# Two output products of each token group moved from the scan into the next group's preparation, with another order of the output stores

## The chip, the cores and the metric

One Trainium2 chip, one of its cores, one launch of one program. The metric is the device time in microseconds (us), the median of several executions. Engines are named as the profile names them: PE (matrix products), DVE (vector), ACT (scalar functions), POOL (GpSimd), SP (issues DMAs).

## The reference

An input x of 4 sequences of 2048 tokens and 256 features goes through a layer norm; its result feeds an attention layer with a gated delta rule and a mixture of experts, and both are added to x. Only the attention is touched here:

```python
q = short_conv(x @ Wq, conv_q); k = short_conv(x @ Wk, conv_k); v = short_conv(x @ Wv, conv_v)
beta = sigmoid(x @ Wb); g = -exp(A_log) * softplus(x @ Wa + dt_bias)
def step(S, inp):                       # per token; q and k are normalised
    S = S * exp(g_t)
    u = (v_t - k_t . S) * beta_t
    S = S + outer(k_t, u)
    return S, q_t . S
o = o * rsqrt(mean(o * o) + eps) * norm_w * silu(x @ Wg)
return o @ Wo                           # 512 -> 256 features, the output product
...
x = x + attention(xn) + experts(xn)
```

There are 8 heads with keys of 128 and values of 64.

## The kernel before, in words

Three stages follow each other: norms and routing, the experts, the attention. The attention begins near 776 us and works in 16 groups. A group holds 128 tokens of each of the four sequences (four lanes of 32 partitions), cut in four chunks of 32 tokens, so that a chunk is 128 rows. The recurrence is solved chunk by chunk: inside a chunk by the inverse of a 32 x 32 triangular matrix, between chunks through the state S.

The order on each engine is written out by hand, in functions of the same names in the block of each engine: `scan(m, par, f)` walks the four chunks of group m and does on the side the first projections of group f = m + 1, and `after_keys(f, par, m)` behind it prepares the rest of group f. The engines meet in counting semaphores, by `wait(engine, name, count)`. The whole is unrolled.

What the change and the prediction touch:

- PE, `project` (L973): ten projections of 128 x 512 for a group, from the columns `xt` into PSUM. Each is followed by ACT (`tap3`, L1230), DVE (`taps`, L1392, with the closing sum L1398) and ACT again (`silu`, L1243): the short convolution. Projections 0 to 4 run in the scan of the group before, 5 to 9 in `after_keys`; 6 to 9 make the queries.
- PE, `norms` (L998), `read_keys` (L1056), `project_gate` (L987, the gate product, one per chunk), `keys` (L1016) and `queries` (L1026): small products; the gate of chunk 3 is the last reader of `xt`.
- SP, `load_columns` (L912): loads the next `xt`, once the last projection and the last gate product are through. `load_stats` (L919) follows it, and POOL's `decay_sums` (L1678) waits for those statistics. `load_rows` (L926) loads the rows of x into `xr`, four DMAs, once all stores of the group before have landed; `store` (L931) writes a finished chunk out, four DMAs.
- DVE, `invert` (L1463 to L1467): the triangular inverse, a chain of some 70 dependent steps; other DVE work of `after_keys` is fitted between its links by a generator, `others()`. Its last two steps are the scaling L1466 and the transpose L1467.
- PE, `solve` (L1079): needs that inverse and DVE's residual (L1484); ACT spreads its result (L1293), and L1095 adds it to the state.
- PE, `out` (L1127): the output product of one chunk, four matrix products of 128 x 256 in one PSUM bank, which the trace shows as eight entries. DVE adds it to `xr` (L1535). ACT's `turn` (L1300) copies the transposed rows into `oT`, of which there is one.

For every group, `out` of chunks 0 and 1 stands in chunks 2 and 3 of the scan, between the key read and the solve, and `out` of chunks 2 and 3 in `after_keys`.

Of the kernel before, what the change touches and what calls it, by code (L numbers as in the profile page):

```python
# [12 lines left out]
ALU = mybir.AluOpType  # L13
# [740 lines left out]
def attention(nc, keep, dims, loaded_params, NPARAM, xf, xnT_d, yg_d, stat_d, of):  # L754
# [11 lines left out]
    with ExitStack() as ctx:  # L766
# [4 lines left out]
        identb = sb("identb", [P, P], BF16); negb = sb("negb", [P, HU, CT], BF16)  # L771
# [4 lines left out]
        tails = sb("tails", [P, QKV, LANES, 3]); corr = sb("corr", [P, QKV, LANES, 3]); ctmp = sb("ctmp", [P, QKV, LANES, 3])  # L776
# [9 lines left out]
        passing = sb("passing", [P, 2, HV]); ks, osq = passing[:, 0], passing[:, 1]  # L786
# [3 lines left out]
        oT = sb("oT", [P, VC, P]); yb = sb("yb", [P, GROUP, 2, D]); xr = sb("xr", [P, GROUP, D])  # L790
# [101 lines left out]

        def units(cp):

            return slice(HU * cp, HU * cp + HU)
# [12 lines left out]
        def _(sp):  # L908
# [19 lines left out]
            def store(m, c):  # L928
                wait(sp, "fin_done", GROUP * m + c + 1)
                for l in range(LANES):  # L930
                    sp.dma_start(out_v[l, bass.ds(GROUP * m + c, 1)].rearrange("o t d -> (o t) d"), xr[lane_rows(l), c, :]).then_inc(out_stored[c % 2], 16)  # L931
# [18 lines left out]
        def _(pe):  # L950
# [25 lines left out]
            def project_gate(m, c):  # L976
                if c == 0:
                    wait(pe, "oT_done", GROUP * m)
                elif c == 1:
                    wait(pe, "fin_done", GROUP * m)  # L980
# [21 lines left out]
            def decays(m, cp):  # L1002
# [6 lines left out]
                MM(pB[:, 1, :], identb[:, :], negb[:, :, :], start=False, stop=True).then_inc(s["dexp_ready"], 1)  # L1009
# [73 lines left out]
            def apply_state(m, c, two):  # L1083
# [3 lines left out]
                if two == 0:  # L1087
                    wait(pe, "ktok_done", 2 * n + 2)
                    wait(pe, "fin_done", n - 1 if c else n)
# [31 lines left out]
            def out(m, c):  # L1121
                n = GROUP * m + c
                wait(pe, "oT_done", n + 1)
                wait(pe, "s_done", n + (2 if c + 1 < GROUP else 1))
                wait(pe, "fin_done", n)
                for j in range(VC):
                    last = MM(pE[:, 0:D], oT[:, j, :], wo[:, j, :], start=(j == 0), stop=(j == VC - 1))  # L1127
                last.then_inc(s["wo_ready"], 1)

            def after_keys(f, par, m):  # L1130
# [23 lines left out]
                project(f, 9)  # L1154
                norms(f, 1)
# [59 lines left out]
        def _(act):  # L1215
# [80 lines left out]
            def turn(m, c):  # L1296
                n = GROUP * m + c
                wait(act, "otr_ready", n + 1)
                wait(act, "wo_ready", n)
                A(oT[:, :, :], turned(c).rearrange("p (j n) -> p j n", j=VC), ACT.Copy).then_inc(s["oT_done"], 1)  # L1300
# [73 lines left out]
        def _(dve):  # L1374
# [4 lines left out]
            V.tensor_scalar(negb[:, :, :], bc(tri_q[:, :], 1, HU), -1.0, -NEG, ALU.add, ALU.mult).then_inc(masks, 1)  # L1379
# [151 lines left out]
            def out(m, c):  # L1531
                n = GROUP * m + c
                wait(dve, "acc2_done", n + 1)
                wait(dve, "wo_ready", n + 1)
                V.tensor_tensor(xr[:, c, :], pE[:, 0:D], xr[:, c, :], op=ALU.add).then_inc(s["fin_done"], 1)  # L1535

            def after_keys(f, par, m):
# [9 lines left out]
                def others():  # L1547
# [16 lines left out]
                    yield from taps(f, par, 9)  # L1564
                    read(f, par, 0)
# [11 lines left out]
            def scan(m, par, f):  # L1577
                more = f is not None
                for c in range(GROUP):
# [3 lines left out]
                    if c >= 2:  # L1583
                        out(m, c - 2)
# [185 lines left out]
```

## Time and profile before

| | |
|---|---|
| three runs | 2799.53, 2798.98, 2792.65 us; median 2798.98 |
| profiled execution | 2794.79 us; span of its instructions 2793.1 us; mean granted TensorE clock 0.956 |
| busy share of the span | PE 82%, DVE 73%, ACT 45%, POOL 41% |
| chain that ended last | PE 28%, DVE 19%, issue 14%, ACT 6%, POOL 3%, DMA 2% |

The span runs from the first to the last instruction of the profiled execution. Busy shares are means over three stages with different limits; the attention, some 2000 of the 2793 us, is read group by group instead. A group takes some 123 us. The chain of waits is followed back from the last instruction to what released each step; "issue" in it is time in which an engine waited for nothing that the profile shows. Matrix products of 32-bit numbers show as two entries each, so the counts behind the x in the trace are twice those of the program, and a few can be missing.

### The profile page before, as it was taken

The page shows a single profiled execution, that of the slowest core. Times are in us where ns is not written, and L with a number is a line of the kernel's source. Part 1 is how long each engine was busy: PE and PEld are TensorE (multiplying, and loading weights), DVE is VectorE, ACT ScalarE, POOL GpSimd, SP SyncE. Part 2 cuts the span into 40 slices and gives each one's busy share as a digit, 9 for nine tenths or more (in the row PEclk, how much of TensorE's full clock was granted, in tenths as well). Part 3 has the DMA queues.
Part 4 walks back from the last instruction along what each step waited for, and adds up shares of the span by engine and source line. Part 5 has one row for each costly group of instructions (what it writes and reads, how often), then busy time and mean ns, then how long its engine had stood idle before and what let it go on. Part 6 is the DMA issues. An engine that isn't in the chain of part 4 may idle for free.

```text
span 2793.1 us, 93096 instructions
## 1 busy us (share of the span) xinstructions
PE 2286.3 (82%) x36510; PEld 1662.7 (60%) x36542; DVE 2042.5 (73%) x3917; ACT 1254.6 (45%) x3095; POOL 1151.7 (41%) x1143
## 2 busy tenths in 40 slices
PE   4544999999967887889797887979788787978877
PEld 4543999999935564646455564645556464655546
DVE  6662232232258989798888889888888989889895
ACT  0001444434344554555555554555454455555453
POOL 3773444444432433425243342525243343524323
PEclk9997999999989999999999999999999999999998
DMA  5663222222210101010010101011010101101010
GB/s 171 206 234 123 72 72 72 73 72 70 68 36 15 30 16 37 6 38 20 24 32 14 30 16 38 9 35 32 14 30 16 38 6 38 32 13 31 15 29 10
DMA packets 105639, 135.01 MB, mean 48 GB/s; under 512 B 39360, under 2 KB 78816, under 8 KB 105056
## 3 DMA queue, kind: packets, MB, share of 16 engines
q0 software_dynamic: 23552, 61.38, 7.2%
q1 hardware_dynamic: 62448, 40.55, 5.6%
q10 hardware_dynamic: 19312, 28.33, 2.9%
q8 instruction: 254, 4.16, 0.6%
q14 instruction: 73, 0.60, 0.1%
HBM read 76.18 MB, written 54.00 MB: 47 GB/s over the span
## 4 chain that ended last, share of the span: by engine, by line
PE 28%; DVE 19%; issue 14%; ACT 6%; POOL 3%; DMA 2%; DVEq 0%; POOLq 0%; SPq 0%; ACTq 0%; PEldq 0%
DVE att_cv L1392 12%; PE att_psA L973 9%; PE att_psC L973 4%; PE att_psS L1127 4%; DMA att_xt<-xn_cols 2%; PE att_psS L1026 2%; PE att_psS L1095 2%; ACT att_W L1293 2%; PE att_psC L987 2%; ACT att_cv L1230 1%; PE att_psC L1056 1%; DVE att_vr L1425 1%; ACT att_t L1280 1%; PE att_psA L1016 1%; DVE att_cv L1398 1%
## 5 line engine op out<-in xcount | busy, mean ns | idle before, releaser
L1392 DVE SCALAR_TENSOR_TENSOR att_cv<-att_psA,att_cw,att_cv 128x508 f32<-128x508 f32 (+2 forms) x660 | 459.8, 734 | 46.4 <-ACT att_cv L1230 46.4
L973 PE MATMUL att_psA<-att_xt,att_wqkv 128*128 128x512 f32 x880 | 411.9, 612 | 67.8 <-DMA att_xt<-xn_cols 46.2
L1691 POOL TENSOR_TENSOR att_Sd<-att_S,att_mst 128x1024 f32<-128x1024 f32 x128 | 243.6, 1903 | 534.9 <-DVE att_S L1492 534.9
L973 PEld LDWEIGHTS att_psA<-att_xt,att_wqkv 128*128 128x128 f32 x880 | 161.2, 193 | 259.1 <-issue 188.8
L1095 PE MATMUL att_psS<-att_W,att_ktok 128*128 128x128 f32 x2048 | 257.9, 279 | 35.0 <-ACT att_W L1293 27.1
L1095 PEld LDWEIGHTS att_psS<-att_W,att_ktok 128*128 128x128 f32 x2048 | 242.1, 193 | 48.6 <-ACT att_W L1293 33.3
L734 PE MATMUL moe_psHT<-moe_xT,moe_w1s 128*128 128x128 f32 x2176 | 267.9, 277 | 0.0
L744 PE MATMUL moe_psY<-moe_w,moe_hT 128*128 x1088 | 257.2, 379 | 0.0
L734 PEld LDWEIGHTS moe_psHT<-moe_xT,moe_w1s 128*128 128x128 f32 x2176 | 256.6, 194 | 0.2
L701 DVE TENSOR_TENSOR moe_y<-moe_psY,moe_b2b 128x256 f32<-128x256 f32 x136 | 57.8, 425 | 271.0 <-PE moe_psY L744 271.0
L1678 POOL TENSOR_TENSOR att_qg<-tri_q,att_mst 128x512 f32<-128x512 f32 x32 | 33.4, 1042 | 537.1 <-DMA att_mst<-token_stats 528.2
L675 ACT ACTIVATE moe_hT<-moe_psHT,moe_b1T 128x128 f32<-128x128 f32 x544 | 155.5, 369 | 201.5 <-PE moe_psHT L734 201.5
L1392 DVE SCALAR_TENSOR_TENSOR att_cv<-att_psC,att_cw,att_cv 128x508 f32<-128x508 f32 (+2 forms) x300 | 212.5, 734 | 25.4 <-ACT att_cv L1230 25.4
L1293 ACT ACTIVATE att_W<-att_psC 32x512 f32<-32x512 f32 x256 | 150.5, 588 | 157.8 <-PE att_psC L1079 154.7
L744 PEld LDWEIGHTS moe_psY<-moe_w,moe_hT 128*128 128x128 f32 x1088 | 196.4, 190 | 21.1
L638 POOL DMA_DIRECT2D expert_out<-moe_y x136 | 105.4, 775 | 230.4 <-DVE moe_y L701 216.5
L1492 DVE TENSOR_TENSOR att_S<-att_psS,att_Sd 128x1024 f32<-128x1024 f32 x128 | 155.9, 1218 | 56.6 <-PE att_psS L1095 56.6
L973 PE MATMUL att_psC<-att_xt,att_wqkv 128*128 128x512 f32 x400 | 181.7, 597 | 6.5 <-DVE att_cv L1398 5.8
L693 DVE COPY moe_w1s<-moe_w 128x1024 f32 x136 | 94.4, 694 | 121.7 <-issue 109.3
L1228 ACT ACTIVATE att_tails<-att_psA 128x24 f32<-128x24 f32 x110 | 21.0, 191 | 322.1 <-PE att_psA L973 322.1
L1465 DVE TENSOR_TENSOR att_lanes<-att_lanes,att_lane_t 128x30 f32<-128x30 f32 (+14 forms) x480 | 157.7, 328 | 8.2
L632 POOL DMA_INDIRECT moe_xt<-xn_rows,moe_ids x136 | 132.5, 974 | 73.7 <-issue 40.4
(243 smaller groups left out, 4569.4 us busy)
## 6 DMA issues: line engine op xcount, KB each, us to landing
expert_out<-moe_y POOLq DMA_DIRECT2D x136, 128.0 KB, 2.0
route_x_in<-in_L_attn_x_dram SPq DMA_DIRECT2D x64, 128.0 KB
xn_rows<-route_xn ACTq DMA_DIRECT2D x16, 512.0 KB, 3.7
xn_cols<-route_xnT ACTq DMA_DIRECT2D x16, 512.0 KB, 3.1
moe_w<-in_L_ffn_W_dram ACTq DMA_DIRECT2D x2, 4096.0 KB, 24.2
att_xt<-xn_cols SPq DMA_DIRECT2D x16, 512.0 KB, 4.4
att_xr<-in_L_attn_x_dram SPq DMA_DIRECT2D x64, 128.0 KB
out_dram<-att_xr SPq DMA_DIRECT2D x256, 32.0 KB, 1.8
```

What stands on the lines that cost most here:

```text
L632: pool.indirect_dma_start(xt[:, par], None, xn_d[:, :], bass.IndirectOffsetOnAxis(ap=ids[:, par, 0:1], axis=0)).then_inc(x_loaded[par], 16)
L675: last = nc.scalar.activation(hT[:, par, c], psHT[par][:, c * P:(c + 1) * P], ACT.Relu, bias=b1T[:, bass.ds(e * HC + c, 1)])
L734: last = nc.tensor.matmul(psHT[par][:, c * P:(c + 1) * P], w1s[:, par, d, c * P:(c + 1) * P], xT[:, par, d], start=(d == 0), stop=(d == DC ...
L744: last = nc.tensor.matmul(psY[par][:, 0:D], hT[:, par, c], w2[:, bass.ds(e, 1), c].rearrange("p o n -> p (o n)"), start=(c == 0), stop=(c ...
L973: last = MM(pair_bank(m, j)[:, h, :], wqkv[:, c, (2 * j + h) * P:(2 * j + h + 1) * P], xt[:, c, :], start=(c == 0), stop=(c == DC - 1))
L1095: last = MM(pS[:, h // 4, 2 * DV * (h % 4):2 * DV * (h % 4) + 2 * DV], ktok[:, c % 2, h, :], W[:, h, 2 * two:2 * two + 2, :], start=True, ...
L1127: last = MM(pE[:, 0:D], oT[:, j, :], wo[:, j, :], start=(j == 0), stop=(j == VC - 1))
L1293: last = A(W[r, :, l, :], heads(pC[r, 0, :]), ACT.Copy)
L1392: V.scalar_tensor_tensor(out=late, in0=by_lane(src[:, h, :])[:, :, 0:LT - d], scalar=cw[:, 2 * j + h, TAPS - 1 - d:TAPS - d], in1=late, op ...
L1465: link(V.tensor_tensor(lanes[:, j + 1:32, 0:j], lanes[:, j + 1:32, 0:j], tmp, op=ALU.add))
L1492: V.tensor_tensor(new, pS[:, :, :].rearrange("p b (h l v) -> p (b h) l v", l=2, v=DV), old, op=ALU.add).then_inc(s["s_done" if two else "s ...
L1691: G.tensor_tensor(new, old, bc(mst[:, par, c, 4 + 2 * two:6 + 2 * two, :], 3, DV), op=ALU.mult).then_inc(s["sd_done" if two else "sd_half" ...
```

## The change

Of each group but the last, `out` of chunks 0 and 1 leaves the scan. It now stands in the `after_keys` that follows: on PE behind the last projection (9), ahead of the second norms; on DVE, as two adds, behind the last convolution sum, in the generator of the inversion. In the last group, which has no `after_keys`, both stand in chunk 3. The products of chunks 0 and 1 go into the two halves of PSUM bank 0 of `pB`, which the key transposes use, so PE waits there for ACT's last copy of those, and DVE waits for both products before the first add. `oT` becomes three buffers. The order of finished chunks of a group is 2, 3, 0, 1, and SP stores them so. Three things make room in SBUF: the mask `negb` is kept once and read 16 times by one product, `ks` and `osq` share a tile, `ctmp` is shorter. In the cut diff below, `out`, the lines behind `project(f, 9)` and those of the scan are PE's, the last piece is DVE's `others()`.

```diff
-        passing = sb("passing", [P, 2, HV]); ks, osq = passing[:, 0], passing[:, 1]
+        ks = sb("ks", [P, HV])[:, :]; osq = ks
-        oT = sb("oT", [P, VC, P]); yb = sb("yb", [P, GROUP, 2, D]); xr = sb("xr", [P, GROUP, D])
+        oT = sb("oT", [P, 3, VC, P]); yb = sb("yb", [P, GROUP, 2, D]); xr = sb("xr", [P, GROUP, D])
+        def out_bank(c):
+            return pE[:, 0:D] if c >= 2 else pB[:, 0, D * c:D * c + D]
+        def outs_made(m, c):
+            return GROUP * m + (c if m == NG - 1 else (c + 2) % GROUP) + 1
...
             def store(m, c):
-                wait(sp, "fin_done", GROUP * m + c + 1)
+                wait(sp, "fin_done", outs_made(m, c))
...
-                for c in range(GROUP):
+                for c in range(GROUP) if f is None else (2, 3, 0, 1):
                     store(m, c)
...
-                MM(pB[:, 1, :], identb[:, :], negb[:, :, :], start=False, stop=True).then_inc(s["dexp_ready"], 1)
+                MM(pB[:, 1, :], identb[:, :], bc(negb[:, :], 1, HU), start=False, stop=True).then_inc(s["dexp_ready"], 1)
...
             def out(m, c):
                 wait(pe, "oT_done", n + 1)
-                wait(pe, "s_done", n + (2 if c + 1 < GROUP else 1))
-                wait(pe, "fin_done", n)
+                if c >= 2:
+                    wait(pe, "s_done", GROUP * (m + 1))
+                    wait(pe, "fin_done", outs_made(m, c) - 1)
+                else:
+                    wait(pe, "ktok_done", 2 * GROUP * (m + 1) + (4 if m < NG - 1 else 0))
...
                 project(f, 9)
+                if m is not None:
+                    out(m, 0)
+                    out(m, 1)
                 norms(f, 1)
...
-                    if c >= 2:
-                        out(m, c - 2)
+                    if not more and c == 3:
+                        out(m, 0)
+                        out(m, 1)
...
                     yield from taps(f, par, 9)
+                    if m is not None:
+                        out(m, 0)
+                        yield
+                        out(m, 1)
+                        yield
                     read(f, par, 0)
```

On PE, the end of `after_keys`, from the last projection on; before:

```order
L973 MATMUL att_psA<-att_xt,att_wqkv 128x512 x4
L998 MATMUL att_psB<-att_sq,att_sel 32x128 x8
L1056 MATMUL att_psC<-att_S,att_kT 32x64 x32
L987 MATMUL att_psC<-att_wg,att_xt 32x512 x8
L998 MATMUL att_psB<-att_sq,att_sel 32x128 x8
L1026 MATMUL att_psS<-att_qT,att_kT 32x32 x128
```

and with the change:

```order
L981 MATMUL att_psA<-att_xt,att_wqkv 128x512 x4
L1139 MATMUL att_psB<-att_wo,att_oT 128x256 x8
L1006 MATMUL att_psB<-att_sq,att_sel 32x128 x8
L1064 MATMUL att_psC<-att_S,att_kT 32x64 x32
L995 MATMUL att_psC<-att_wg,att_xt 32x512 x8
L1006 MATMUL att_psB<-att_sq,att_sel 32x128 x8
L1034 MATMUL att_psS<-att_qT,att_kT 32x32 x128
```

Two output products, eight instructions, came in ahead of the norms, the first key read, a gate product and the query products.

On DVE, the same stage, from the closing sum of the last convolution on, between links of the inversion; before:

```order
L1398 TENSOR_TENSOR att_cv<-att_cv,att_corr 128x8x3
L1465 TENSOR_TENSOR att_lanes<-att_lanes,att_lane_t 128x16x15
L1477 TENSOR_TENSOR att_passing<-att_psC,att_mst 128x512
L1484 TENSOR_TENSOR att_R<-att_vr,att_passing 128x512
L1463 TENSOR_TENSOR att_lane_t<-att_lanes 128x240
```

and with the change:

```order
L1417 TENSOR_TENSOR att_cv<-att_cv,att_corr 128x8x3
L1484 TENSOR_TENSOR att_lanes<-att_lanes,att_lane_t 128x16x15
L1554 TENSOR_TENSOR att_xr<-att_psB,att_xr 128x256 x2
L1482 TENSOR_TENSOR att_lane_t<-att_lanes 128x240
L1496 TENSOR_TENSOR att_ks<-att_psC,att_mst 128x512
```

The two adds stand behind the first link after that sum; the scaled key read and the residual moved one link and two links on.

On PE, chunk 3 of a scan, from its projection to the query read; before:

```order
L973 MATMUL att_psA<-att_xt,att_wqkv 128x512 x4
L1056 MATMUL att_psC<-att_S,att_kT 32x64 x32
L1127 MATMUL att_psS<-att_wo,att_oT 128x256 x4
L1079 MATMUL att_psC<-att_R,att_Y 32x64 x32
L1067 MATMUL att_psC<-att_S,att_qT 32x64 x32
```

and with the change:

```order
L981 MATMUL att_psA<-att_xt,att_wqkv 128x512 x4
L1064 MATMUL att_psC<-att_S,att_kT 32x64 x32
L1087 MATMUL att_psC<-att_R,att_Y 32x64 x32
L1075 MATMUL att_psC<-att_S,att_qT 32x64 x32
```

The output product between the key read and the solve is gone; chunk 2 reads the same.

## Rows read from the trace of the kernel before

**Rows 1.** The chain that ended last, in order of time: start us, us, what.

```profile
1721.79 0.19 DVE att_cv L1398
...
1722.54 0.62 ACT att_qT L1243
...
1728.25 3.44 PE att_psC L987 x14
...
1731.75 4.16 DMA att_xt<-xn_cols
...
1735.95 3.71 PE att_psA L973 x8
```

**Rows 2.** Timeline of PE, 1709 to 1745: start, duration, [idle before, releaser].

```profile
1714.92 1.10 PE L1056 MATMUL att_psC<-att_S,att_kT 128*32 128x64 f32 x64 [0.74 <-DVE att_cv L1398]
1715.84 1.90 PE L987 MATMUL att_psC<-att_wg,att_xt 128*32 128x512 f32 x16
...
1723.21 3.41 PE L1026 MATMUL att_psS<-att_qT,att_kT 128*32 128x32 f32 x235 [5.03 <-ACT att_qT L1243]
...
1739.58 1.09 PE L1079 MATMUL att_psC<-att_R,att_Y 32*32 32x64 f32 x64
```

**Rows 3.** Table of stretches: length, busy of each engine, then PEclk, DMA, GB/s.

```profile
1702.00:1718.00 16.00, 13.43 (x163) 7.12 (x160) 15.46 (x34) 12.00 (x26) 0.00 (x0) 1.00 0.04 11
...
1722.00:1732.00 10.00, 7.36 (x272) 4.34 (x272) 9.28 (x24) 2.50 (x4) 0.00 (x0) 0.50 0.01 2
...
1804.00:1806.00 2.00, 2.00 (x7) 1.63 (x6) 1.90 (x3) 0.00 (x0) 0.00 (x0) 0.50 0.03 8
```

**Rows 4.** Timeline of PE, the key products of two groups.

```profile
1799.08 1.57 PE L1016 MATMUL att_psA<-att_kT 128*32 128x32 f32 x161
1802.99 1.05 PE L1016 MATMUL att_psA<-att_kT 128*32 128x32 f32 x95 [2.33 <-issue]
...
2048.64 2.39 PE L1016 MATMUL att_psA<-att_kT 128*32 128x32 f32 x256
```

**Rows 5.** Timeline of DVE, 1721 to 1746: the inversion's last two steps.

```profile
1734.52 1.22 DVE L1466 TENSOR_TENSOR att_lanes<-att_lanes,att_eps_lane 128x1024 f32<-128x1024 f32 x1
1735.78 1.98 DVE L1467 STREAM_TRANSPOSE att_Y<-att_lanes 128x1024 f32<-128x1024 f32 x1
```

**Rows 6.** Timelines of DVE and PE, first and last of 15: inversion's end, solve.

```profile
869.34 1.94 DVE L1467 STREAM_TRANSPOSE att_Y<-att_lanes 128x1024 f32<-128x1024 f32 x1
...
873.62 0.59 PE L1079 MATMUL att_psC<-att_R,att_Y 32*32 32x64 f32 x27
...
2599.27 1.98 DVE L1467 STREAM_TRANSPOSE att_Y<-att_lanes 128x1024 f32<-128x1024 f32 x1
...
2602.79 1.10 PE L1079 MATMUL att_psC<-att_R,att_Y 32*32 32x64 f32 x64
```

**Rows 7.** Timelines of DVE and PE, chunks 2 and 3 of a scan.

```profile
1769.37 1.41 DVE L1484 TENSOR_TENSOR att_R<-att_vr,att_passing 128x512 f32<-128x512 f32 x1
...
1785.24 0.69 DVE L1484 TENSOR_TENSOR att_R<-att_vr,att_passing 128x512 f32<-128x512 f32 x1
1786.48 0.43 DVE L1535 TENSOR_TENSOR att_xr<-att_psS,att_xr 128x256 f32<-128x256 f32 x1 [0.55 <-PE att_psS L1127]
...
1770.89 1.10 PE L1079 MATMUL att_psC<-att_R,att_Y 32*32 32x64 f32 x64 [0.38 <-issue]
...
1784.38 1.99 PE L1127 MATMUL att_psS<-att_wo,att_oT 128*128 128x256 f32 x8
1786.31 1.10 PE L1079 MATMUL att_psC<-att_R,att_Y 32*32 32x64 f32 x64
```

**Rows 8.** Timeline of SP's DMA issues, 1813 to 1820.

```profile
1813.72 1.72 SPq L931 DMA_DIRECT2D out_dram<-att_xr  x4
1817.10 1.77 SPq L926 DMA_DIRECT2D att_xr<-in_L_attn_x_dram  x4
```

**Rows 9.** View of the tile att_xt: its 16 column loads.

```profile
DMA to landing us min/median/max: 4.0/4.4/6.4
```

**Rows 10.** Timeline of POOL: the decay product in two places.

```profile
1737.54 1.04 POOL L1678 TENSOR_TENSOR att_qg<-tri_q,att_mst 128x512 f32<-128x512 f32 x1 [35.55 <-DMA att_mst<-token_stats]
...
1769.19 1.04 POOL L1678 TENSOR_TENSOR att_qg<-tri_q,att_mst 128x512 f32<-128x512 f32 x1
```

More of the change, by code:

```diff
@@ L770, in attention @@
         wqkv, wg, wo, cw, nw, params = (loaded_params[n] for n in ("wqkv", "wg", "wo", "cw", "nw", "loaded"))
-        identb = sb("identb", [P, P], BF16); negb = sb("negb", [P, HU, CT], BF16)
+        identb = sb("identb", [P, P], BF16); negb = sb("negb", [P, CT], BF16)
         half = sb("half", [P, U]); mhalf = sb("mhalf", [P, H])
@@ L775, in attention @@
         kT = sb("kT", [P, 2, H, GT]); qT = sb("qT", [P, H, GT]); vc = sb("vc", [P, VC, GT]); cv = sb("cv", [P, 2, 2, GT]); sq = sb("sq", [P, 2, GT])
-        tails = sb("tails", [P, QKV, LANES, 3]); corr = sb("corr", [P, QKV, LANES, 3]); ctmp = sb("ctmp", [P, QKV, LANES, 3])
+        tails = sb("tails", [P, QKV, LANES, 3]); corr = sb("corr", [P, QKV, LANES, 3]); ctmp = sb("ctmp", [P, QKV, LANES, 2])
         gate = sb("gate", [P, GROUP, HV])
@@ L979, in project_gate @@
                 elif c == 1:
-                    wait(pe, "fin_done", GROUP * m)
+                    wait(pe, "fin_done", GROUP * m - 2)
                 elif c == 2:
@@ L1088, in apply_state @@
                     wait(pe, "ktok_done", 2 * n + 2)
-                    wait(pe, "fin_done", n - 1 if c else n)
+                    if c == 0:
+                        wait(pe, "fin_done", n)
                     wait(pe, "s_done", n)
@@ L1123, in out @@
                 wait(pe, "oT_done", n + 1)
-                wait(pe, "s_done", n + (2 if c + 1 < GROUP else 1))
-                wait(pe, "fin_done", n)
+                if c >= 2:
[3 more added lines that the diff above has]
+                    wait(pe, "ktok_done", 2 * GROUP * (m + 1) + (4 if m < NG - 1 else 0))
                 for j in range(VC):
-                    last = MM(pE[:, 0:D], oT[:, j, :], wo[:, j, :], start=(j == 0), stop=(j == VC - 1))
+                    last = MM(out_bank(c), oT[:, min(c, 2), j, :], wo[:, j, :], start=(j == 0), stop=(j == VC - 1))
                 last.then_inc(s["wo_ready"], 1)
@@ L1298, in turn @@
                 wait(act, "otr_ready", n + 1)
-                wait(act, "wo_ready", n)
-                A(oT[:, :, :], turned(c).rearrange("p (j n) -> p j n", j=VC), ACT.Copy).then_inc(s["oT_done"], 1)
+                if c == 3:
+                    wait(act, "wo_ready", outs_made(m, 2))
+                else:
+                    wait(act, "wo_ready", outs_made(m - 1, 3 if c == 2 else c))
+                A(oT[:, min(c, 2), :, :], turned(c).rearrange("p (j n) -> p j n", j=VC), ACT.Copy).then_inc(s["oT_done"], 1)
             def after_keys(f, par, m):
@@ L1378, in _ @@
             V = nc.vector
-            V.tensor_scalar(negb[:, :, :], bc(tri_q[:, :], 1, HU), -1.0, -NEG, ALU.add, ALU.mult).then_inc(masks, 1)
+            V.tensor_scalar(negb[:, :], tri_q[:, :], -1.0, -NEG, ALU.add, ALU.mult).then_inc(masks, 1)
             V.tensor_scalar(wo[:, :, :], wo[:, :, :], nw[:, 0:1], DV ** 0.5, ALU.mult, ALU.mult).then_inc(masks, 1)
@@ L1533, in out @@
                 wait(dve, "acc2_done", n + 1)
-                wait(dve, "wo_ready", n + 1)
-                V.tensor_tensor(xr[:, c, :], pE[:, 0:D], xr[:, c, :], op=ALU.add).then_inc(s["fin_done"], 1)
+                wait(dve, "wo_ready", outs_made(m, max(c, 1)))
+                V.tensor_tensor(xr[:, c, :], out_bank(c), xr[:, c, :], op=ALU.add).then_inc(s["fin_done"], 1)
             def after_keys(f, par, m):
@@ L1582, in scan @@
                         residual(m, c)
-                    if c >= 2:
-                        out(m, c - 2)
+                    if not more and c == 3:
+                        out(m, 0)
+                        out(m, 1)
                     fill = taps(f, 1 - par, c) if more else iter(())
```

## The prediction, as it was put on record

> **What bounds the kernel now.** I read the chain of waits first, over the stretch between the last projection of a group's after-keys stage and the first solve of the next scan, because the change drops work there. The reader is to see in it one path without a branch [rows 1]: DVE ends the last convolution sum at 1721.97, ACT turns it into queries, PE multiplies them with the keys, PE makes the last gate product, SP's load of the next columns `xt` takes 4.16 us, and PE projects them. Only then does the solve come, at 1739.58 [rows 2]. The timeline of PE shows the second thing: PE stands idle for 5.03 us ahead of the query products [rows 2]. And the table of stretches shows what that costs: from 1722 to 1732 the granted clock is 0.50, the 1.2 GHz level, where 1702 to 1718 had 1.00, the 2.4 GHz level [rows 3]. At the low level the gate product takes from 1728.25 to 1731.69; the same sixteen entries take 1.90 us at the high one [rows 1, 2].
>
> The timeline of DVE says what is next in line. The inversion's last step L1467 ends at 1737.76 and the solve needs it too, so the column path is only 1.82 us longer than DVE's [rows 2, 5]. This stretch occurs 15 times, once for each of the first 15 scans that has a group behind it; in the first the two ends lie 2.34 us apart (871.28 and 873.62), in the last 1.54 us (2601.25 and 2602.79) [rows 6]. The mean of these three, **1.9 us**, is all that can be won before DVE binds.
>
> **Part by part.** *The two output products go into PE's idle gap.* Sixteen entries of L1127 are two products; one takes 1.99 us [rows 7], both some 3.9. They stand behind the last projection, so norms, first key read and third gate slide by that much, less the 0.74 us that the first key read waits today [rows 2]. The 5.03 us of idle shrink to about 1.9 us (5.03 - 3.9 + 0.74), and the query products start no later, since they wait for DVE's sum and ACT. ACT's squares wait for the moved norms and end late by 2 us, but ACT stood waiting for the same sum. Cost nothing; if that cover goes, 1 to 2 us a group.
>
> *The clock.* With the gap mostly filled I take the clock to stay at 1.00. The gate product then takes 1.9 instead of 3.44. For the query products there are two bounds from the key products, which are as many and as large: 2.39 us in one piece, or, with a pause that the profile puts down to issue (2.33 us), from 1799.08 to 1804.04 = 4.96 us [rows 4]. Today they take 1723.21 to 1728.25 = 5.04. I take the upper bound, as most key stages have the pause. So the gate product ends at 1723.2 + 4.96 + 1.9 = **1730.1** instead of 1731.7; ends of this term 1727.5 (no pause) and 1731.7 (the pause lets the clock fall as today).
>
> *SP's queue is moved past.* The two adds on DVE now end near 1722.7 and 1723.1. Behind them SP issues eight stores, 1.72 us for four [rows 8]: until 1726.2. The row load of the next group waits for the stores to land, 1817.10 less 1815.44 = 1.66 us after the last issue, and takes 1.77 us [rows 8]: until **1729.6**. Only then may SP issue the column load. Today all this lay by 1818.87, a hundred microseconds ahead of the next column load. So the columns are asked for at 1730.1, the later of the two, and land 4.2 us on at 1734.3; PE projects until 1738.0. Sharing the DMA engines with 512 KB of rows may add 0 to 2.2 us (the landing was 4.0 at best, 6.4 at worst [rows 9]); I take 0.4, hence 1738.4.
>
> *DVE.* Two adds of 0.43 us at most [rows 7] enter the inversion; they read PSUM and fill the gap behind a dependent step, so 0.6 to 0.85 us, taken as 0.7. L1467 ends at 1738.46. The solve starts then, level with the columns: 1.9 - 0.7 = **1.2 us earlier a group**, 15 x 1.2 = 18 us.
>
> *The scans.* In chunk 2 the product that goes is no gain: the solve waits for DVE's residual, 1.41 us long there and over at 1770.78. In chunk 3 the residual is over at 1785.93 and the solve starts only at 1786.31, behind the output product [rows 7]; where the residual binds, in chunk 2, the solve follows it by 0.11 us (1770.89). So it can start at 1786.04: 0.27 us each, 15 x 0.27 = 4 us. DVE's add goes out of the same place, where DVE then waits for PE anyway.
>
> *The decay product on POOL comes earlier.* The statistics are issued behind the columns, so POOL's L1678, at 1737.54 today [rows 10], comes at 1734.5 to 1736.5. In chunk 2 it ran from 1769.19 to 1770.23, and the residual that began at 1769.37 needed 1.41 us instead of 0.69 [rows 7, 10]. DVE's long step L1466 (1.22 us, two inputs from SBUF) will stand at 1735.2 to 1736.4. Where L1678 begins first, L1466 or a link ahead of it is late by up to 0.9 us; where it begins later, I take nothing as lost: the transpose behind, L1467, has one input. I take a third of the groups: 5 x 0.9 = 4.5 us lost. The page "SBUF — State Buffer", section "Who interferes with whom", of the Trainium skill says that a DVE instruction with two SBUF inputs and a GpSimd one that reads SBUF exclude each other for the whole instruction, and that the one issued first wins; by that rule alone the loss is 0 or the rest of 1.04 us in every group, between 0 and 15 us in all; the rows just named agree with it.
>
> *The rest.* The last scan has no group behind it: both products stand ahead of the solve of chunk 3, one having left chunk 2; PE waits for DVE there too, so the second product's 1.99 us cost 0 to 2, taken as 0.8 once. The broadcast mask, the shared scratch tile and the three transposed buffers add no wait: each was ordered already by DVE's own sequence, or its last reader is a group back.
>
> Sum: 18 + 4 - 4.5 - 0.8 = **16.7 us** off 2794.79, the profiled execution's time: 2778. The median of the runs is 2798.98, and the mean of these three and the profiled one is 2796.5, 1.7 above the profiled; I predict **2779**.
>
> **Rivals.** *POOL takes the gain.* L1678 meets DVE's closing steps in every group. For it: the expected starts overlap. Against: the columns' landing, with which it moves, varies from 4.0 to 6.4 us [rows 9]. Gain 1.2 - 0.9 + 0.27 = 0.6 a group, 9 us: **2788**.
>
> *The path doesn't shorten.* The clock falls all the same, since the shorter idle is followed closely by the issue pause: behind the pause of the key products, without any idle ahead, 1804 to 1806 stood at 0.50 [rows 3, 4]. Against: that fall covered few of the key stages, and here two products of dense work stand close ahead. Then the gate product ends as today, and only chunk 3 gains: 4 us, **2792**.
>
> *Slower, by SP's queue.* Columns that land after 1735.9, today's time, make every group longer. That needs SP free later by 2 us than I reckon, or a landing of 6.4. With issue at 1730.3 and that landing, 1736.7, the solve is at 1740.4: +0.8 - 0.27 = 0.5 a group, 8 us; with issue at 1731.8 it is +2.0, 30 us: 2804 to 2826, middle **2814**. For it: twelve issues and a wait for landings now stand directly ahead of the one load on the path. Against: the sum of their rows leaves 0.5 us, and the DVE bound another. The page "DMA: Bandwidth & Descriptors", section "Queues, rings and completion order", of the Trainium skill says that DMAs of one issuing engine share its rings and that each DMA engine takes descriptors in ring order; by it the columns begin behind the rows' 512 KB, which is this rival's landing; no row here shows the two together.
>
> **The numbers.** Forecast (2768 to 2785) 0.58; POOL 0.15; path unshortened 0.15; SP 0.12. A measurement of this kernel can tell about 0.3%, 8.4 us, from no change: that limit is 2790.6. Faster 0.58 and 0.12 of POOL's 0.15: 0.70; same 0.03 + 0.15 = 0.18; slower 0.12. The low end 2767 takes the gap of the widest groups (2.34), no POOL loss and a solve spread that no longer waits for the projection's eviction: 15 x 1.9 = 29 off 2796.5. The high end 2793 takes in the unshortened path; SP's rival and a rest below stay out.
>
> **What would show it.** Right: PE's idle ahead of the query products under 2.5 us; granted clock near 1.00 from 1722 to 1732's counterpart; SP's row load directly ahead of the column load; the solve led by L1467 rather than by the projection; no output product between key read and solve in chunks 2 and 3. Wrong: a clock of 0.50 in that stretch; a column load that SP issues later than 9.8 us behind the last convolution sum, or that lands later than 14; L1466 at 2 us.

## The result, and the profile after

| | median | runs | ratio to before, 95% interval |
|---|---|---|---|
| before | 2797.15 us | 2792.05 to 2799.95 | |
| changed | 2823.05 us | 2813.01 to 2826.67 | 1.0091 [1.0077, 1.0105] |

The changed kernel is 26 us slower, where 18 us less was forecast; the time lies above the range. Its profiled execution took 2823.8 us (span 2822.2), 29 us more than the profiled one of before. The mean granted clock is 0.954, where it was 0.956.

First the stretch that the prediction was about, in the same group as [rows 1, 2]. PE's timeline in the changed kernel (start, duration, [idle before, releaser]; L1139 output product, L1034 query products, L995 gate, L1006 norms, L981 projection, L1087 solve):

```profile
1721.48 3.62 PE L1139 MATMUL att_psB<-att_wo,att_oT 128*128 128x256 f32 x16
...
1731.25 2.42 PE L1034 MATMUL att_psS<-att_qT,att_kT 128*32 128x32 f32 x235 [2.53 <-ACT att_qT L1259]
1735.37 0.35 PE L1034 MATMUL att_psS<-att_qT,att_kT 128*32 128x32 f32 x19 [1.71 <-issue]
...
1735.59 1.89 PE L995 MATMUL att_psC<-att_wg,att_xt 128*32 128x512 f32 x14
...
1739.16 0.65 PE L1006 MATMUL att_psB<-att_sq,att_sel 128*32 128x128 f32 x16
1742.80 5.40 PE L981 MATMUL att_psA<-att_xt,att_wqkv 128*128 128x512 f32 x8 [3.00 <-DMA att_xt<-xn_cols]
1748.13 1.09 PE L1087 MATMUL att_psC<-att_R,att_Y 32*32 32x64 f32 x64
```

The table of stretches of the same place (length, busy time of PE, of its weight loads, of DVE, ACT and POOL, then PEclk, which is the granted clock, DMA share, GB/s):

```profile
1730.00:1735.00 5.00, 2.40 (x235) 2.22 (x236) 4.83 (x14) 2.22 (x3) 0.00 (x0) 1.00 0.18 48
...
1738.20:1742.80 4.60, 1.54 (x81) 1.30 (x81) 4.09 (x16) 1.75 (x8) 0.00 (x0) 1.00 0.75 203
1742.80:1748.20 5.40, 5.40 (x12) 2.08 (x16) 4.81 (x7) 0.00 (x0) 1.83 (x1) 0.68 0.01 3
```

SP's DMA issues there (L939 stores, L934 rows, L920 columns), and DVE's steps (L1554 the two moved additions, L1485 and L1486 the inversion's end):

```profile
1730.72 4.11 SPq L939 DMA_DIRECT2D out_dram<-att_xr  x8
1736.12 1.76 SPq L934 DMA_DIRECT2D att_xr<-in_L_attn_x_dram  x4
1737.97 0.55 SPq L920 DMA_DIRECT2D att_xt<-xn_cols  x1
```

```profile
1730.27 0.75 DVE L1554 TENSOR_TENSOR att_xr<-att_psB,att_xr 128x256 f32<-128x256 f32 x2
...
1742.86 1.22 DVE L1485 TENSOR_TENSOR att_lanes<-att_lanes,att_eps_lane 128x1024 f32<-128x1024 f32 x1
1744.12 1.94 DVE L1486 STREAM_TRANSPOSE att_Y<-att_lanes 128x1024 f32<-128x1024 f32 x1
```

The last convolution sum ends at 1730.01 here. This is the group nearest to the forecast. The idle ahead of the query products fell from 5.03 to 2.53 us (forecast some 1.9), the clock is 1.00, the gate product takes 1.89, SP's rows end 7.87 us after the sum (forecast 7.6), the columns land at 12.8 (forecast 12.7). Then PE has waited 3.00 us for them, the clock falls a little into projection 0, and that takes 5.40 us instead of 3.71. The solve comes 18.12 us after the sum; in this group before it was 17.61 (1739.58 less 1721.97 [rows 1, 2]). The low stretch of [rows 3] did not go: it moved from the gate product to the projection behind it.

Second, chunks 1, 2 and 3 of one scan, PE's timeline (L1064 key read, L1087 solve, L1075 query read):

```profile
2013.07 1.09 PE L1087 MATMUL att_psC<-att_R,att_Y 32*32 32x64 f32 x64 [1.75 <-issue]
...
2027.10 1.10 PE L1064 MATMUL att_psC<-att_S,att_kT 128*32 128x64 f32 x64
2030.50 1.82 PE L1087 MATMUL att_psC<-att_R,att_Y 32*32 32x64 f32 x64 [2.30 <-issue]
2032.25 1.94 PE L1075 MATMUL att_psC<-att_S,att_qT 128*32 128x64 f32 x64
...
2047.22 1.09 PE L1087 MATMUL att_psC<-att_R,att_Y 32*32 32x64 f32 x64 [1.59 <-issue]
```

```profile
2024.00:2030.00 6.00, 4.20 (x72) 2.08 (x70) 4.99 (x6) 2.02 (x5) 5.14 (x4) 1.00 0.01 3
2030.00:2034.00 4.00, 3.50 (x128) 3.31 (x128) 3.96 (x7) 1.60 (x3) 0.00 (x0) 0.58 0.02 4
```

Where the output product of 1.99 us stood, PE is now idle for 2.30 us ahead of the solve (0.38 before [rows 7]), and the clock falls over the solve and the query read: 1.82 and 1.94 us instead of 1.10 each. The solve to solve time, chunk 2 to 3, is then 16.7 us; in the three groups without a fall or a pause it is 15.15, 0.27 less than the 15.42 of before, as forecast. With the fall it is 1.3 us more. It falls so in 11 of 15 groups; before, in none (there four groups lost 0.7 to 1.7 us here to issue pauses at full clock). The profile puts the idle down to issue, but DVE's residual (L1503, 2028.99 to 2030.40) ends 0.10 us ahead of the solve, so this is the wait for DVE that the prediction named. In the other four groups the idle is as long and no fall follows:

```profile
1779.42 1.10 PE L1087 MATMUL att_psC<-att_R,att_Y 32*32 32x64 f32 x64 [2.30 <-issue]
```

The last scan shows the fall once more:

```profile
2778.15 1.10 PE L1064 MATMUL att_psC<-att_S,att_kT 128*32 128x64 f32 x64 [0.88 <-DVE att_S L1511]
2782.30 1.93 PE L1087 MATMUL att_psC<-att_R,att_Y 32*32 32x64 f32 x64 [3.06 <-issue]
2784.17 1.94 PE L1075 MATMUL att_psC<-att_S,att_qT 128*32 128x64 f32 x64
```

The trace of before shows this price in its own last scan: the solve of chunk 1, without an output product ahead of it, is slow behind 3.05 us of idle, and that of chunk 2, behind its product (L1127), is not:

```profile
2740.14 1.93 PE L1079 MATMUL att_psC<-att_R,att_Y 32*32 32x64 f32 x64 [3.05 <-issue]
...
2753.05 1.99 PE L1127 MATMUL att_psS<-att_wo,att_oT 128*128 128x256 f32 x8
2756.17 1.09 PE L1079 MATMUL att_psC<-att_R,att_Y 32*32 32x64 f32 x64 [1.13 <-issue]
```

The groups by line, with busy time and mean ns, then the idle ahead of them, of the kernel before (solve L1079, projections into this bank L973) and of the changed one say the same over the whole span:

```profile
L973 PE MATMUL att_psA<-att_xt,att_wqkv 128*128 128x512 f32 x880 | 411.9, 612 | 67.8 <-DMA att_xt<-xn_cols 46.2 <-DVE att_cv L1398 19.7 <-DVE att_Y L1431 1.8
L1079 PE MATMUL att_psC<-att_R,att_Y 32*32 32x64 f32 x4096 | 71.8, 218 | 41.9 <-issue 37.3 <-DVE att_Y L1467 4.6
```

```profile
L981 PE MATMUL att_psA<-att_xt,att_wqkv 128*128 128x512 f32 x880 | 424.3, 627 | 73.4 <-DMA att_xt<-xn_cols 53.1 <-DVE att_cv L1417 19.4 <-DVE att_Y L1450 0.8
L1087 PE MATMUL att_psC<-att_R,att_Y 32*32 32x64 f32 x4096 | 75.6, 224 | 94.9 <-issue 90.7 <-DVE att_Y L1486 4.1
```

The idle ahead of the solves grew by 53 us, which is what the removed products leave; the projections became 12.4 us dearer at the same count.

Third, behind the key products. Their issue pause was there before [rows 4], and the fall behind it in 3 of 15 groups; now in 10. The two stretches below are such a pause and the 3.5 us behind it:

```profile
2062.00:2064.70 2.70, 1.25 (x103) 1.21 (x104) 2.66 (x5) 0.00 (x0) 1.62 (x4) 1.00 0.03 6
2064.70:2068.20 3.50, 3.50 (x11) 2.74 (x11) 3.40 (x7) 0.00 (x0) 0.07 (x1) 0.52 0.00 0
```

Means over the 15 groups, from the timelines, in us after the last convolution sum where nothing else is said:

| | before | changed | forecast |
|---|---|---|---|
| last gate product ends | 9.75 | 8.96 | 8.1 |
| columns issued / landed | 9.85 / 14.31 | 9.33 / 14.05 | 8.1 / 12.7 |
| projection 0 takes | 3.8 | 4.5 | 3.7 |
| inversion ends | 15.79 | 16.05 | 16.5 |
| solve of chunk 0 | 18.09 | 18.54 | 16.5 |
| solve of chunk 2 to that of 3 | 15.80 | 16.46 | 15.53 |
| key products to the third sum behind them | 25.09 | 25.83 | unchanged |
| whole group | 123.53 | 125.25 | 122.1 |

15 x 1.72 = 25.8 us, 2.1 more in the last scan and 0.9 ahead of the first group make the 29 us. Of the 25.8, chunk 2 to 3 has 15 x 0.66 = 9.9, the column stretch 6.8, the stretch behind the key products 11.1; the rest of the group gives back 2. Set against the forecast, which had the column stretch 13.5 us shorter (18 less POOL's 4.5) and chunk 3 by 4, the column stretch is off by 20 us, chunk 2 to 3 by 14 and the key products by 11.

### The profile page after: what moved, and what is told of

Its sections match the earlier page's. It is cut to its first block, busy times and chain, and to the rows that moved or that the text cites. A ratio compares the mean times of both kernels' runs of the same rounds, so it can differ in the third digit from the quotient of the medians.

```text
span 2822.2 us, 93127 instructions
## 1 busy us (share of the span) xinstructions
PE 2305.5 (82%) x36541; PEld 1686.3 (60%) x36542; DVE 2042.4 (72%) x3917; ACT 1253.4 (44%) x3095; POOL 1149.0 (41%) x1143
## 4 chain that ended last, share of the span: by engine, by line
PE 29%; DVE 17%; issue 14%; ACT 5%; DMA 3%; POOL 2%; SPq 1%; DVEq 0%; POOLq 0%; ACTq 0%; PEldq 0%
DVE att_cv L1411 10%; PE att_psA L981 10%; PE att_psC L981 4%; PE att_psS L1104 4%; DMA att_xt<-xn_cols 2%; PE att_psS L1139 2%; ACT att_W L1309 2%; PE att_psC L1087 2%; PE att_psC L1064 1%; DVE att_cv L1417 1%; ACT att_cv L1246 1%; PE att_psA L1024 1%; DVE att_vr L1444 1%; DVE att_lanes L1484 1%; DVE att_lane_t L1482 1%
## 5 line engine op out<-in xcount | busy, mean ns | idle before, releaser
L981 PE MATMUL att_psA<-att_xt,att_wqkv 128*128 128x512 f32 x880 | 424.3, 627 | 73.4 <-DMA att_xt<-xn_cols 53.1
L981 PEld LDWEIGHTS att_psA<-att_xt,att_wqkv 128*128 128x128 f32 x880 | 166.0, 199 | 272.8 <-issue 197.0
L1703 POOL TENSOR_TENSOR att_qg<-tri_q,att_mst 128x512 f32<-128x512 f32 x32 | 34.4, 1076 | 538.5 <-DMA att_mst<-token_stats 530.8
L981 PE MATMUL att_psC<-att_xt,att_wqkv 128*128 128x512 f32 x400 | 182.8, 600 | 5.8 <-DVE att_cv L1417 5.8
L1482 DVE TENSOR_TENSOR att_lane_t<-att_lanes 128x30 f32<-128x30 f32 (+14 forms) x480 | 156.7, 327 | 7.5 <-issue 0.2
```

The costliest lines, as they stand in the source:

```text
L981: last = MM(pair_bank(m, j)[:, h, :], wqkv[:, c, (2 * j + h) * P:(2 * j + h + 1) * P], xt[:, c, :], start=(c == 0), stop=(c == DC - 1))
L1482: link(V.tensor_tensor(tmp, lanes[:, j + 1:32, j:j + 1].to_broadcast([P, 31 - j, j]), lanes[:, j:j + 1, 0:j].to_broadcast([P, 31 - j, j]), ...
```

## The experiments

Theory: PE's idle time costs by the clock, so work that leaves a place where nobody waits for it can cost more than it took. Rivals: SP's queue holds up the columns; the moved work itself delays somebody. The tool is a filler: products of constant data, whose results nobody reads, into a bank that is free at that place.

```python
def fill(bank, k):
    for j in range(k):
        MM(bank, wo[:, j % VC, 0:P], wo[:, j % VC, :], start=True, stop=True)
```

**Filler in chunk 2 of the changed kernel.**

```diff
                         read_keys(m, par, c)
+                    if more and c == 2:
+                        fill(pE[:, 0:D], VC)
```

> The changed kernel, with a filler of eight PE entries (the size of one output product, on constant operands, into the bank where the moved product used to go) between the key read and the solve of chunk 2 of the first 15 scans. In the changed kernel PE is idle there for 2.3 us, and in most groups the solve and the query read behind it run at the 1.2 GHz level (1.82 and 1.94 us instead of 1.10 each, together 1.55 us). Clock theory: with PE busy there again the clock stays up, the time from the solve of chunk 2 to that of chunk 3 falls from a mean of 16.46 us to 15.2 to 15.6, and the kernel from 2823 to about 2806 (2802 to 2812). SP queue theory (the stores and row loads ahead of the column load are the cost): no change, 2821 to 2825.

Measured: 2804.95 us, ratio 1.0034 [1.0016, 1.0051]. More work made the kernel some 16 us faster (1.0091 less 1.0034). In the profiled executions it is 18.3 us, and chunk 2 to 3, now 15.28 us in the mean, has 15 x 1.18 = 17.7 of them. PE's timeline shows the solve at full clock again:

```profile
2019.47 1.99 PE L1145 MATMUL att_psS<-att_wo 128*128 128x256 f32 x8
2021.84 1.10 PE L1087 MATMUL att_psC<-att_R,att_Y 32*32 32x64 f32 x64 [0.37 <-issue]
2022.86 1.10 PE L1075 MATMUL att_psC<-att_S,att_qT 128*32 128x64 f32 x64
```

**The kernel before with less work in chunk 2.** The output product of chunk 0 is cut to 32 columns of one of its four parts, so chunk 0's output is left out; nothing else moves.

```diff
+                if c == 0:
+                    MM(pE[:, 0:CT], oT[:, 0, :], wo[:, 0, 0:CT], start=True, stop=True).then_inc(s["wo_ready"], 1)
+                    return
                 for j in range(VC):
                     last = MM(pE[:, 0:D], oT[:, j, :], wo[:, j, :], start=(j == 0), stop=(j == VC - 1))
```

> The kernel before, with the output product of chunk 0 of each group cut to one product of 32 columns (the output of that chunk is left out by this); it stands between the key read and the solve of chunk 2, and the rest is unchanged. Less work and no wait more. Clock theory: PE is idle there for about 2.2 us, the solve and query read of chunk 2 run low in most groups, and the kernel gets slower, by about 10 x 1.55 = 15 us: 2805 to 2817. SP queue theory, or that the product was free there: no change, 2794 to 2799.

Measured: 2814.81 us, ratio 1.0065 [1.0043, 1.0088]: the removal alone, without any moved product, store or wait, costs 18 us. In its profile chunk 2 to 3 has 8 us of the loss (16.36 us in the mean), and the stretch behind the key products 12 (25.89), so only the first part is the direct price of the place. Its timeline, in one of 9 groups with a slow chunk 2 (eight by the clock, one by an issue pause at full clock); the granted clock from 1904.8 to 1908.8 is 0.57:

```profile
1902.43 0.41 PE L1127 MATMUL att_psS<-att_wo,att_oT 128*128 128x32 f32 x2
1904.80 1.84 PE L1079 MATMUL att_psC<-att_R,att_Y 32*32 32x64 f32 x64 [1.96 <-issue]
1906.57 1.93 PE L1067 MATMUL att_psC<-att_S,att_qT 128*32 128x64 f32 x64
```

**The kernel before with filler in the gap.** Eight products behind projection 9, where the change puts its two output products; the wait is the one that they have.

```diff
                 project(f, 9)
+                if m is not None:
+                    wait(pe, "ktok_done", 2 * GROUP * f + 4)
+                    fill(pB[:, 0, 0:D], 2 * VC)
                 norms(f, 1)
```

> The kernel before, nothing moved, with a filler of sixteen PE entries (the size of two output products, constant operands, into the bank of the key transposes) behind the last projection, where the change puts the two products. So only the idle time ahead of the query products is filled, and neither the scans nor SP's queue change. Clock theory: the gate product behind the queries runs at the 2.4 GHz level in about half of the groups, as in the changed kernel, the columns are asked for up to 2 us earlier, and the kernel gains 10 to 20 us: 2777 to 2787; were the gain given back by a longer idle ahead of the projection, which then runs low (5.4 us instead of 3.7), it would be 2793 to 2799. SP queue theory: the full gain that was forecast, 2774 to 2780.

Measured: 2795.45 us, ratio 0.9995 [0.9977, 1.0013]. The gate product ended 0.8 us earlier, as wanted (8.95), the columns landed at 13.61, but projection 0 ran low in 4 of 15 groups (before: 1) and the solve came at 17.88. That is the second branch of what was expected, the gain given back, and filling the gap alone is worth nothing that can be measured.

**Row loads behind the columns, in the changed kernel.**

```diff
             def scan(m, par, f):
-                load_rows(m)
                 if f is not None:
                     load_columns(f)
                     load_stats(f, 1 - par)
+                load_rows(m)
```

> The changed kernel, with SP's four row loads issued behind the column and statistics loads instead of ahead of them. Clock theory: the column load is held up by the rows in 6 of 15 groups only, by 0.4 to 1.3 us, so 3 to 5 us come back: about 2819 (2815 to 2823). SP queue theory: the columns land about 1 to 2 us earlier in every group and most of the loss of 26 us goes: 2795 to 2805.

Measured: 2814.56 us, ratio 1.0075 [1.0048, 1.0101], which overlaps the changed kernel's interval; the time lies just below the range of the clock theory. SP issued the columns at 9.08 instead of 9.33, yet they landed no earlier (14.10 instead of 14.05): the transfer is longer with the rows right behind it than with the rows ahead of it. The view of the tile `xt`, of the changed kernel and then of this one:

```profile
DMA to landing us min/median/max: 4.0/4.6/6.2
```

```profile
DMA to landing us min/median/max: 4.2/5.0/7.5
```

The three further kernels below with late rows have a median of 4.7, and the four further ones with the rows ahead 4.4 to 4.6. Late rows are worth 8 us by the medians of the runs and 4.5 by the ratios, where the queue theory wanted 18 to 28. So the queue is at most a small part of the loss.

**Filler in chunks 2 and 3.** The edit is the first one with `c >= 2`.

> The changed kernel with four filler products (8 instructions, results never read) in chunk 2 and the same four in chunk 3, between the key read and the solve, so that the TensorE load of both chunks is that of before, while the moved products still run behind projection 9. The falls of the clock behind the key products stood in 9 or 10 of 15 groups of the changed kernel and of the run with the chunk 2 filler, in 3 of 15 before. Theory A (the work missing in chunk 3 sets them off): they return to about 3 of 15, which gives about 10 us against the run with the chunk 2 filler alone (2805), less 15 x 0.27 = 4 for the longer chunk 3: about 2799. Rival B (these falls are a matter of how the pause in the key products lies in time, and no moved part sets them off): they stay at 7 or more of 15, and the time is 2805 + 4 = 2809.

Measured: 2809.96 us, ratio 1.0039 [1.0026, 1.0052]; by the time rival B. The profiled execution had 3 falls behind the key products, as theory A wanted, but it was the fastest of its runs (2798.35), so that count can't carry theory A.

**Sixteen filler products ahead of projection 0.** Three kernels: the changed one, that with the chunk 2 filler and the late rows, and the one before with the gap's filler.

```diff
                         norms(m, 3)
                         if more:
+                            wait(pe, "taps_done", PAIRS * f)
+                            fill(pA[:, 0, 0:D], 4 * VC)
                             project(f, 0)
```

> The changed kernel with sixteen filler products (32 instructions, 1.7 us at full clock, results never read) between the last norm product and projection 0, where TensorE waits 2 to 3 us for the columns. Theory: the low projections (5.4 us instead of 3.7 in 8 of 15 groups) come from this idle stretch, so with the filler they run at full clock and the solve comes 0.8 us a group earlier, 15 x 0.8 = 12: 2811. The falls in chunk 2 and behind the key products stay. Rival (the low projections come from something else, such as the columns' transfer): no gain, or the filler itself runs low and delays projection 0: 2823 to 2832.

> The changed kernel with three edits together: the four filler products in chunk 2, the sixteen ahead of projection 0, and the row loads issued behind the columns. If the three causes add: 2823 - 18 (chunk 2, measured) - 8 (rows late, measured) - 12 (columns, forecast) = 2785, below the kernel before (2799). If the idle time ahead of projection 0 is not what makes it run low: 2797 or more. The falls behind the key products stay in either case.

> The kernel before with filler in both gaps of the column stretch: eight products behind projection 9 (as in the run before with that filler alone, 2795) and sixteen ahead of projection 0. Theory: the first filler gave 0.75 us on the gate product and lost most of it to projections 0 that ran low in 5 of 15 groups; with the second filler these run at 3.7 us, the solve comes 0.6 us a group earlier than with the first alone, and the time is 2795 - 9 = 2786, faster than before by 0.45%. Rival: the low projections stay, or the filler is late where the columns land early: 2793 to 2800.

Measured: 2869.64, 2850.92 and 2857.89 us, ratios 1.0262 [1.0238, 1.0286], 1.0188 [1.0171, 1.0205] and 1.0205 [1.0184, 1.0225]. All three missed, by an error in the sizing: four products take 1.99 us (the filler's row above), and the sixteen took 7.2, not 1.7, and held projection 0 until 18.3 to 18.7 us after the sum. They still answered the question: behind a filler without idle, projection 0 took 3.6 us in all 45 groups.

**Four filler products ahead of projection 0.** The same edit with `VC`, in the changed kernel, in that with the chunk 2 filler and the late rows, and in the one before with the gap's filler.

> The changed kernel with four filler products (8 instructions) instead of sixteen between the last norm product and projection 0. In the run with sixteen, the filler took 7.56 us in a group that was read, not 1.7, so it delayed projection 0 by some 4 us; yet behind it projection 0 took 3.60 us in all 15 groups. Four take 1.8 to 1.9 us at full clock, about what lies between the norm products (about +11.8 us after the last convolution sum) and the columns' landing (+14.05). Theory: projection 0 takes 3.7 us in at least 12 of 15 groups and starts when the columns have landed, so the solve comes at about +17.8 instead of +18.54: 15 x 0.75 = 11 us, so 2812. Rival (the falls come in spite of the filler, or the filler runs into the columns' landing): 2820 to 2830.

> The changed kernel with four filler products in chunk 2, four ahead of projection 0, and the row loads behind the columns. If the causes add: 2823 - 18 (chunk 2, measured) - 8 (rows late, measured) - 11 (columns, forecast) = 2786, 0.5% faster than the kernel before (2799). If the columns' filler doesn't help: 2797 or more.

> The kernel before with eight filler products behind projection 9 and four (not sixteen) ahead of projection 0. Theory: 2795 (first filler alone, measured) less 15 x 0.5 = 8 for the projections 0 that ran low in 5 of 15 groups: 2787. Rival: no gain, 2793 to 2800.

Measured: 2819.57 us, 1.0075 [1.0054, 1.0096]; 2794.11 us, 0.9984 [0.9970, 0.9998]; 2789.60 us, 0.9968 [0.9952, 0.9983]. Projection 0 ran low in 0, 1 and 1 of 15 groups. Its place in the second of these kernels, PE's timeline:

```profile
1728.57 1.99 PE L1145 MATMUL att_psA<-att_wo 128*128 128x256 f32 x8
1731.74 3.70 PE L981 MATMUL att_psA<-att_xt,att_wqkv 128*128 128x512 f32 x8 [1.18 <-DMA att_xt<-xn_cols]
1735.37 1.09 PE L1087 MATMUL att_psC<-att_R,att_Y 32*32 32x64 f32 x64
```

Alone in the changed kernel it gave some 4 us (1.0091 less 1.0075, intervals that overlap), at the edge of the rival's range: no projection ran low, as the theory had it, but the solve moved by 0.46 us and not by 0.75, and the falls behind the key products stood in 13 groups of the profiled execution. With the chunk 2 filler and the late rows as well the whole loss is gone, some 30 us (1.0091 less 0.9984), though the 2786 that the sum of the three gave was not reached. The third kernel is faster than both the one before and the changed one: by 0.3% of before, about what can be told from no change, and its time lies between the theory's 2787 and the rival's 2793.

**Fillers in chunks 2 and 3, and late rows.**

> The changed kernel with four filler products in each of chunks 2 and 3 and the row loads issued behind the columns: what is left against the kernel before with the filler behind projection 9 (2795) is then only the moved additions on VectorE (0.27 us a group in the inversion, 4 us in all) and the order of the stores. If the account of the loss is whole: 2799 to 2804. If something is missing from it (the other stores' order, a transfer, a wait): 2810 or more, no better than with the two fillers alone (2810).

Measured: 2808.16 us, ratio 1.0039 [1.0024, 1.0054], between the two branches and nearer to the one in which something is missing. Its profile points at projection 0, which ran low in 9 of 15 groups, with the solve at 19.04. Against the profiled execution of the kernel with the filler ahead of projection 0 (2794.64, solve at 18.22) that is 15 x 0.82 = 12 us; but the profiled execution was the slowest of its runs (2815.65), 21 us above the other, so 9 us of this difference lie elsewhere.

Three counts over the thirteen further profiles, the changed kernel's among them, and that of before:

| | groups |
|---|---|
| chunk 2 to 3 over 15.9 us, full work in chunk 2 (nine kernels) | 27 of 135 |
| the same, work gone or cut (five kernels) | 52 of 75 |
| granted clock under 0.70 in the 4 us from the solve of chunk 2 on, full work in chunk 2 | 0 of 135 |
| the same, work gone or cut | 49 of 75 |
| projection 0 low, no work in the gap, no filler ahead of it (two kernels) | 3 of 30 |
| the same, work in the gap, no filler ahead of it (six kernels) | 34 of 90 |
| the same, filler ahead of it (six kernels) | 2 of 90 |

The count by the clock is the sharp one: it is either at 0.69 or less there or at 0.99 and more, and every fall stands where the product is gone or cut. Of the 27 slow groups with full work, 26 had a clock of 1.00 from solve to solve (the other 0.91); most of them show an issue pause instead. The solve of chunk 1 has no product ahead of it in any of these kernels; in their first 15 scans it waits 1.75 us, and the clock stays at 1.00 there in all 210 groups.

## Why the prediction was wrong

**The steps that failed.** Two are shown, and this is the first: "In chunk 2 the product that goes is no gain" costed an edit at nothing because the solve waits for DVE. That the solve waits is true, and the 0.27 us of chunk 3 came out to the hundredth (15.15 in place of 15.42). But the sentence named no cover: the product kept PE busy in that wait. Without it PE idles 2.30 us, the clock falls over the two steps behind, and both are on the path. Removing it alone cost 18 us, 8 of them, by the profile, in chunk 2 to 3; putting the load back gave 16 of the 26 us. The prediction had both rows that it needed: idle and low clock side by side [rows 2, 3], and a solve in a gap that only a product filled [rows 7]. It applied them to the gap that the change fills, and not to the one that it opens. The Trainium skill, page "TensorE: Matmul & The Clock Gate", section "HAM oscillation — how this bites in real kernels", tells of a kernel whose bursts of products each start at the low clock because of the wait ahead of them; the trace agrees in 11 of 15 groups, as with the solve of 1.82 us behind 2.30 us of idle, where one behind the filler takes 1.10.

**The clock in the column stretch** is the second, and the larger by time. "With the gap mostly filled I take the clock to stay at 1.00" came true in a third of the groups: the gate product ran at full clock, all or most of it, in 5 of 15 (2 of 15 before); in 10 the clock fell over it as the rival of the unshortened path said, behind the issue pause in the query products. PE then waited for the columns, 2.70 us in the mean, and projection 0, priced from [rows 1] at 3.7 us, took 5.4 to 5.6 in 7 groups, three with the gate product at full clock and four with it low. Only two groups were free of both. That the idle ahead of projection 0 makes it run low is shown by the fillers (34 of 90 groups without one, 2 of 90 with). The gain of 0.8 us on the gate product became a loss of 0.45 us on the solve.

**SP's queue** was undersized: the 7.87 us of the group above (forecast 7.6) are the earliest end of the rows in the 14 groups that load them here, and the mean is 8.95. It held the columns up in 7 of 15 groups, by 0.4 to 1.3 us. As a cause of the loss it fails: the columns landed earlier than before in the mean, and late rows brought them in no sooner. The 4.2 + 0.4 us of the sum for the columns' way is the median measured, 4.6. The rival had taken 6.4 us for a load behind the rows; the longest of the sixteen was 6.2 (6.4 before). The Trainium skill, page "DMA: Bandwidth & Descriptors", section "Queues, rings and completion order", says that each DMA engine takes descriptors in ring order; of a wait behind the rows the trace shows 0.2 us in the median (4.6 against 4.4 before). The rival's time of 2814 lies nearer to the result than my forecast, but its mechanism isn't what happened.

**DVE** was oversized: the inversion ends 0.27 us later, not 0.7, though the two additions take 0.75. **POOL** was charged 4.5 us and cost nothing: L1485 takes 1.22 or 1.23 us in all 16 inversions. POOL's product (L1703) never began ahead of L1485, which was the condition of the charge. In three groups it began while L1485 ran, and then POOL's took longer, 1.22 to 1.83 us instead of 1.04:

```profile
1743.16 1.83 POOL L1703 TENSOR_TENSOR att_qg<-tri_q,att_mst 128x512 f32<-128x512 f32 x1 [35.05 <-DMA att_mst<-token_stats]
```

The rule of the Trainium skill, page "SBUF — State Buffer", section "Who interferes with whom", had 0 to 15 us, by which of the two is issued first; the trace agrees with it and came out at its lower end. **The last scan** lost 2.1 us, not 0.8; ahead of chunk 2's solve stand 3.06 us of idle, 1.13 before, and the solve and query read behind it ran low (rows above). The forecast end of the column stretch was reached in one group, the first, where no rows are loaded in it and no fall came: its solve stood 16.20 us after the sum, right behind the inversion.

**What stays open.** The falls behind the key products took 11 us, and no part of the change touches that place. They were seen in 3 to 10 of 15 groups with full work in chunk 2, and in 7 to 13 without; the two ranges overlap, one profile is one execution, and neither filler decided it. The counts lean to the missing work: 53 of 135 groups with it in place, 51 of 75 without. Yet in the five kernels without it, the falls came in 31 of the 49 groups whose chunk 2 fell and in 20 of the 26 whose chunk 2 did not, so no tie to the fall in chunk 2 shows. That the change sets them off is not shown.

## What to carry to other kernels

Work off the critical path can be cover for the clock: before moving a product out of a place where PE would otherwise wait, read how long PE will be idle there, and price the steps behind it at both clock levels. Filling one gap only pays if the next wait on the same path doesn't become the gap; check each wait in turn up to the step that ends the stretch. And where a wait can't be removed, a few products that nobody reads, short enough to end before the data come, can give back what the move cost: here, with the late rows, 1.0091 became 0.9984.

## What the runs showed of the hardware

Ahead of the solve in chunk 2, 2.30 us of PE idle, and 1.96 us in one kernel, were followed by a granted clock of 0.57 to 0.69 over the next 4 us in 49 of 75 groups, and by 1.00 in the other 26; with eight entries of 1.99 us in that place a fall followed in none of 135. Behind 1.75 us of idle in chunk 1 none followed in 210, nor behind 2.53 and 1.71 us with 2.42 us of products between them (the rows above). So the same idle can end either way, and a removed product changes how often. Putting eight entries back made a kernel 16 us faster.

The landing of the columns took 4.3 to 4.4 us in the median in the five kernels without rows near it, 4.4 to 4.6 in the five with a load of rows issued directly ahead of them, and 4.7 to 5.0 in the four with that load directly behind. And where POOL's product began while DVE's L1485 ran, POOL's took 1.22 to 1.83 us instead of 1.04, and DVE's 1.22 or 1.23 as in the other groups.
